# VectorE adds the halves of z's squares, and ScalarE writes the normalised embedding as scale and bias

**Profile.** The page is one execution under the profiler, slowest core; times in us unless marked ns, Lnnn a source line. Parts: engine busy times, 40 slices in busy tenths (PEclk is TensorE's granted clock), DMA queues, the critical chain, the costliest instruction groups (busy, mean ns, idle before and its releaser), DMA issues.

```text
span 384.8 us, 4989 instructions
## 1 busy us (share of the span) xinstructions
PE 366.3 (95%) x1744; PEld 277.9 (72%) x1744; DVE 317.7 (83%) x588; ACT 225.2 (59%) x372; POOL 36.3 (9%) x35
## 2 busy tenths in 40 slices
PE   0989999999999999999999999999999999999995
PEld 0555454556687978657887988875688988888884
DVE  0179999989998999996868899987766567899895
ACT  3215864445436399766543389985326148799990
POOL 5210500000105300001002010010001010010000
PEclk9999999999999999999999999999999999999999
DMA  4590200030000100000010000000010000000002
GB/s 123 188 423 20 56 0 0 3 109 1 2 0 14 43 0 1 2 1 2 0 56 1 2 0 0 0 3 1 0 56 0 2 0 2 0 3 0 0 29 82
DMA packets 4392, 11.76 MB, mean 31 GB/s; under 512 B 1040, under 2 KB 1424, under 8 KB 3984
## 3 DMA queue, kind: packets, MB, share of 16 engines
q1 hardware_dynamic: 3600, 9.34, 6.4%
q0 software_dynamic: 768, 2.11, 2.0%
HBM read 9.35 MB, written 2.10 MB: 30 GB/s over the span
## 4 chain that ended last, share of the span: by engine, by line
PE 81%; issue 8%; DVE 5%; POOL 2%; ACT 1%; DMA 1%; POOLq 0%; DVEq 0%; ACTq 0%
PE pf L1876 16%; PE pa L1876 12%; PE pa L1869 10%; PE pf L2073 10%; PE pf L2053 6%; PE pf L1869 5%; PE pa L1988 5%; PE pa L2073 3%; PE pa L1882 2%; PE pa L1919 2%; PE pf L1988 2%; PE pa L1961 1%; PE pf L2002 1%; PE pf L1882 1%; POOL rs L410 1%
## 5 line engine op out<-in xcount | busy, mean ns | idle before, releaser
L2073 PE MATMUL pf<-wf,ring 128*128 128x256 f32 x192 | 44.0, 380 | 0.0
L2073 PEld LDWEIGHTS pf<-wf,ring 128*128 128x128 f32 x192 | 36.0, 190 | 5.4 <-issue 0.5
L2053 PE MATMUL pf<-w_hi,ring_r 128*128 128x256 f32 x132 | 24.5, 282 | 0.0
L559 ACT ACTIVATE sact<-pf 128x512 f32<-128x512 f32 (+1 forms) x18 | 10.8, 598 | 23.1 <-PE pf L1876 22.9
L1876 PE MATMUL pf<-fx_hi,wup_lo 128*128 128x512 f32 x66 | 21.3, 403 | 0.0
L2053 PE MATMUL pf<-w_lo,ring_r 128*128 128x256 f32 x72 | 20.5, 290 | 0.7 <-DVE ring_r L1235 0.7
L603 ACT ACTIVATE ring<-ring_i 128x512 f32<-128x512 int32 x24 | 14.9, 627 | 10.0 <-DVE ring_i L1292 9.9
L2053 PEld LDWEIGHTS pf<-w_hi,ring_r 128*128 128x128 f32 x132 | 20.7, 188 | 0.0
L1876 PE MATMUL pf<-fx_lo,wup_hi 128*128 128x512 f32 x66 | 20.7, 394 | 0.0
L1876 PE MATMUL pf<-fx_hi,wup_hi 128*128 128x512 f32 x66 | 20.7, 395 | 0.0
L416 POOL TENSOR_TENSOR msz<-msz,vecs 128x4 f32<-128x4 f32 x4 | 4.8, 1200 | 163.5 <-ACT msz L542 163.5
(11 more groups left out here) (297 smaller groups left out, 977.7 us busy)
## 6 DMA issues: line engine op xcount, KB each, us to landing
out<-resid SPq DMA_DIRECT2D x8, 256.0 KB, 2.0
wup_lo_raw<-w_up SPq DMA_DIRECT2D x1, 1408.0 KB, 7.9
wf_lo_raw<-w_f SPq DMA_DIRECT2D x1, 1024.0 KB, 11.3
wf<-w_f SPq DMA_DIRECT2D x1, 1024.0 KB, 4.8
wqkv_lo_raw<-w_qkv SPq DMA_DIRECT2D x1, 768.0 KB, 4.0
w_lo_raw<-w SPq DMA_DIRECT2D x1, 768.0 KB, 9.3
wmix<-w_mix SPq DMA_DIRECT2D x1, 512.0 KB, 5.0
wexp_lo_raw<-w_exp SPq DMA_DIRECT2D x1, 256.0 KB, 2.8
```

The source lines that it names most:

```text
L2053: mm = nc.tensor.matmul(ps[:, c0:c0 + D], x[:, j, cols], w[:, j, :], start=False, stop=(j == UP - 1 and p == 1), skip_group_check=True)
L2073: mm = nc.tensor.matmul(FPS[c][t // 2][:, (t % 2) * D:(t % 2 + 1) * D], F[c].hq[:, g % 4, t * P:(t + 1) * P], wf2[:, g, :], start=(g == 0 ...
```

**Old kernel.**

| what | value |
|---|---|
| median of three runs | 386.36 us (385.98 to 386.91) |
| profiled execution, its own time | 386.57 us |
| its span in the trace | 384.8 us |
| PE (TensorE) busy | 366.3 us, 95% |
| DVE (VectorE) busy | 317.7 us, 83% |
| ACT (ScalarE) busy | 225.2 us, 59% |
| POOL (GpSimd) busy | 36.3 us, 9% |
| chain that ended last | PE 81%, issue 8%, DVE 5% |

**Computes.**

```python
h = embedding(x) + routed_correction(x)          # per token, 256 wide
y = (h - mean(h)) / sqrt(var(h) + 1e-5)          # _layernorm, "y" in the kernel
n = rmsnorm(y, norm1_w)                          # feeds convolution, queries, keys, values
z = y + gmix * local + (1 - gmix) * attn         # mixed output of convolution and attention
ms = mean(square(z), axis=-1)
h2 = z * rsqrt(ms + 1e-6) * norm2_w              # feeds the gated feed-forward w1, w2, w3
h = h + z + ffn(h2)
h = h + fixed_point_ffn(layernorm(h))            # piecewise linear GELU, rounded to 1/256
```

**Change tried.** The sum of squares: VectorE adds the two halves of the squares into the first one, and TensorE takes one product for each 128 tokens in place of two. The embedding y: VectorE works out `ys1 = -mean * rstd` in one small instruction per chunk, and ScalarE writes y as `rstd * h + ys1`, where VectorE wrote `(h - mean) * rstd`. The lists of stages of all engines are laid anew; the cut diff shows the lists only where they touch these two.

```diff
+            def token_y(c, i):                       # now on ScalarE
+                act.wait_ge(ys_ok, c + 1)
+                if c >= 2:
+                    act.wait_ge(yT_ps, 2 * BEFORE[c] + 2)
+                for t in (2 * i, 2 * i + 1):
+                    nc.scalar.activation(A[c].y[:, t * D:(t + 1) * D], H[c][:, t * D:(t + 1) * D], ACT.Identity,
+                                         scale=rs1[:, c % 2, t, 0:1], bias=ys1[:, c % 2, t:t + 1]).then_inc(y_ok, 1)
...
-            def token_y(c, i):
+            def y_shift(c):
                 dve.wait_ge(rstd1_ok, c + 1)
-                for t in (2 * i, 2 * i + 1):
-                    nc.vector.tensor_scalar(A[c].y[:, t * D:(t + 1) * D], H[c][:, t * D:(t + 1) * D], mv1[:, c % 2, t, 0:1],
-                                            rs1[:, c % 2, t, 0:1], ALU.subtract, ALU.mult).then_inc(y_ok, 1)
+                nc.vector.scalar_tensor_tensor(ys1[:, c % 2, :], mv1[:, c % 2, :, 0], -1.0, rs1[:, c % 2, :, 0], ALU.mult, ALU.mult
+                                               ).then_inc(ys_ok, 1)
...
+            def z_squares(c):
+                dve.wait_ge(zsq_ok, 2 * c + 2)
+                nc.vector.tensor_tensor(F[c].zsq[:, 0, :], F[c].zsq[:, 0, :], F[c].zsq[:, 1, :], ALU.add).then_inc(zss_ok, 1)
...
             def z_square_sum(c):
-                pe.wait_ge(zsq_ok, 2 * c + 2)
+                pe.wait_ge(zss_ok, c + 1)
...
                 for t in range(TT):
-                    for k in range(KD):
-                        mm = nc.tensor.matmul(FPS[c][2][:, t:t + 1], F[c].zsq[:, k, t * P:(t + 1) * P], ones[:, 0:1],
-                                              start=(k == 0), stop=(k == KD - 1))
+                    mm = nc.tensor.matmul(FPS[c][2][:, t:t + 1], F[c].zsq[:, 0, t * P:(t + 1) * P], ones[:, 0:1], start=True, stop=True)
                 mm.then_inc(ms_ps, 1)
...
             token_norm(0)                            # GpSimd's list
+            gather(2)
             token_norm(1)
-            gather(2)
...
-            token_y(0, 0)                            # VectorE's list
-            token_y(0, 1)
...
             y_back(1, 1)                             # TensorE's list, chunk 0
-            mix_gate(1, 0)
-            z_square_sum(0)
             pe.wait_ge(exp_lo_ok, 1)
             expand(2, 0)
             expand(2, 1)
+            z_square_sum(0)
+            mix_gate(1, 0)
             z_scale(0)
```

More of the change, by code:

```diff
@@ L657, in _ @@
             gate_tanh(0, 1)
+            token_y(0, 0)
+            token_y(0, 1)
+            queries_in(1, 0)
+            queries_exp(1, 0)
             queries_in(1, 1)
             queries_exp(1, 1)
+            values_in(1, 0)
+            values_in(1, 1)
+            high_part(wup_hi, wup_raw, ld_up, up_hi_ok)
             attn_out(0, 0)
             attn_out(0, 1)
-            values_in(1, 1)
+            token_y(1, 0)
+            token_y(1, 1)
+            mix_tanh(0, 0)
             conv_tanh(1, 0)
@@ L708, in _ @@
             keys_exp(2, 1)
+            conv_tanh(2, 0)
+            conv_tanh(2, 1)
+            n_in(0, 0)
+            n_in(0, 1)
+            values_in(2, 0)
             conv_split(2, 0)
             conv_split(2, 1)
-            n_in(0, 0)
-            values_in(2, 0)
-            n_in(0, 1)
             queries_in(2, 0)
+            queries_in(2, 1)
+            values_in(2, 1)
             queries_exp(2, 0)
-            values_in(2, 1)
-            queries_in(2, 1)
             queries_exp(2, 1)
@@ L721, in _ @@
             segment_number(0, 0)
+            segment_number(0, 1)
             gelu_left(0, 0)
-            gelu_right(0, 0)
-            segment_number(0, 1)
             quantised(0, 1)
             quantised(0, 2)
+            gelu_right(0, 0)
+            segment_number(0, 2)
             gelu_left(0, 1)
             gelu_right(0, 1)
[L729 to L732, removed]
+            quantised(0, 3)
             segment_number(0, 3)
             widen(2)
-            quantised(0, 3)
+            hidden_out(0, 0)
+            local_out(2, 0)
+            hidden_out(0, 1)
             local_out(2, 1)
@@ L738, in _ @@
             gelu_right(0, 2)
+            gelu_left(0, 3)
             quantised(0, 4)
             segment_number(0, 4)
-            hidden_out(0, 1)
+            gelu_right(0, 3)
             gate_tanh(2, 0)
+            quantised(0, 5)
+            segment_number(0, 5)
             gate_tanh(2, 1)
-            quantised(0, 5)
-            gelu_left(0, 3)
-            gelu_right(0, 3)
+            hidden_out(0, 2)
+            z_square(1, 0)
             z_square(1, 1)
-            segment_number(0, 5)
-            hidden_out(0, 2)
             gelu_left(0, 4)
[L751 to L754, removed]
             gelu_right(0, 4)
             segment_number(0, 6)
+            quantised(0, 6)
+            hidden_out(0, 3)
             gelu_left(0, 5)
+            attn_out(2, 0)
+            attn_out(2, 1)
+            z_mean(1)
             gelu_right(0, 5)
             hidden_out(0, 4)
+            token_y(2, 0)
             gelu_left(0, 6)
+            gelu_right(0, 6)
             segment_number(0, 7)
+            token_y(2, 1)
             hidden_out(0, 5)
+            quantised(0, 7)
             mix_tanh(2, 0)
             mix_tanh(2, 1)
-            gelu_right(0, 6)
-            quantised(0, 7)
             gelu_left(0, 7)
-            z_mean(1)
+            token_in(3, 0)
+            token_in(3, 1)
+            hidden_out(0, 6)
             gelu_right(0, 7)
-            hidden_out(0, 6)
-            hidden_out(0, 7)
             z_split(1, 0)
             z_split(1, 1)
+            hidden_out(0, 7)
             domain_rows(3)
-            token_in(3, 0)
-            token_in(3, 1)
-            up_silu(1, 0)
             masked_split(3, 0)
             masked_split(3, 1)
-            act3_split(1, 0)
+            up_silu(1, 0)
             up_silu(1, 1)
             up_silu(1, 2)
+            act3_split(1, 0)
             act3_split(1, 1)
@@ L792, in _ @@
             norm_in(3, 1)
+            token_y(3, 0)
             conv_tanh(3, 0)
+            conv_tanh(3, 1)
             keys_in(3, 0)
@@ L810, in _ @@
             quantised(1, 0)
-            segment_number(1, 1)
-            quantised(1, 1)
             gelu_left(1, 0)
             gelu_right(1, 0)
+            segment_number(1, 1)
+            segment_number(1, 2)
             gelu_left(1, 1)
+            quantised(1, 1)
+            quantised(1, 2)
             gelu_right(1, 1)
[L817 to L820, removed]
+            widen(3)
             hidden_out(1, 0)
@@ L824, in _ @@
             hidden_out(1, 1)
+            segment_number(1, 3)
+            segment_number(1, 4)
+            quantised(1, 3)
+            quantised(1, 4)
+            local_out(3, 0)
             gelu_left(1, 3)
-            segment_number(1, 4)
-            quantised(1, 4)
-            widen(3)
+            gelu_right(1, 3)
             hidden_out(1, 2)
-            gelu_right(1, 3)
+            z_square(2, 1)
+            token_y(3, 1)
             gelu_left(1, 4)
+            gelu_right(1, 4)
+            local_out(3, 1)
+            segment_number(1, 5)
             quantised(1, 5)
[L833 to L836, removed]
+            quantised(1, 6)
             segment_number(1, 6)
-            quantised(1, 6)
-            z_square(2, 0)
-            z_square(2, 1)
+            hidden_out(1, 3)
             gate_tanh(3, 0)
-            hidden_out(1, 3)
+            gate_tanh(3, 1)
+            hidden_out(1, 4)
             gelu_left(1, 5)
             gelu_right(1, 5)
-            z_mean(2)
-            gate_tanh(3, 1)
-            hidden_out(1, 4)
+            gelu_left(1, 6)
+            gelu_right(1, 6)
             segment_number(1, 7)
             quantised(1, 7)
+            z_mean(2)
             attn_out(3, 0)
-            gelu_left(1, 6)
+            attn_out(3, 1)
             hidden_out(1, 5)
-            gelu_right(1, 6)
             gelu_left(1, 7)
-            attn_out(3, 1)
             gelu_right(1, 7)
             z_split(2, 0)
+            hidden_out(1, 6)
+            mix_tanh(3, 0)
+            mix_tanh(3, 1)
+            hidden_out(1, 7)
             z_split(2, 1)
-            mix_tanh(3, 0)
-            hidden_out(1, 6)
-            hidden_out(1, 7)
             up_silu(2, 0)
+            act3_split(2, 0)
             up_silu(2, 1)
-            mix_tanh(3, 1)
             up_silu(2, 2)
-            act3_split(2, 0)
-            up_silu(2, 3)
             act3_split(2, 1)
@@ L870, in _ @@
             act3_split(2, 2)
+            z_square(3, 1)
+            up_silu(2, 3)
+            up_silu(2, 4)
             act3_split(2, 3)
-            up_silu(2, 4)
-            z_square(3, 1)
+            act3_split(2, 4)
             up_silu(2, 5)
-            act3_split(2, 4)
             act3_split(2, 5)
@@ L921, in _ @@
             gelu_left(2, 5)
+            n_in(3, 0)
+            n_in(3, 1)
```

(260 more changed lines are left out.)

312 lines of the change are left out of this document (144 added, 168 removed).

**After the run.** Run time went down by 0.59%.

The changed kernel takes 384.08 us (median of 6 runs, 383.51 to 384.79) against 386.17 us (6 runs of before). The ratio is 0.9941 with a 95% interval of 0.9927 to 0.9954, so 2.3 us less (0.59% of 386.2), between 1.8 and 2.8.

What follows compares the result with a forecast made beforehand. TensorE was taken to bound the kernel: 386.4 us before, less 3.4 us of square-sum products, plus 0.4 us for a late addition in chunk 3, gives 383.4 us, with a range of 381.4 to 386.2 us.

Steps and rivals of the forecast that it cites:

- The direction and the cause: Whole kernel: work taken from TensorE shortens the span almost by its own length; chance 0.82 for faster by over 0.2%.
- The work removed: Sums of z's squares, four chunks: half the products go, half of 4 x 1.7 us, 3.4 us less on TensorE.
- what is given back: Chunk 3's square sum: a late VectorE addition opens a wait on TensorE, 0.4 us allowed.
- The other lists keep up: Condition for TensorE's saving to count; VectorE's additions, some 0.68 us per chunk, 2.7 us in all, lie off TensorE's busy time.
- The relief of VectorE by y: VectorE loses sixteen writes of y; helps most between 45 and 90 us, where it is busy 43.06 of 45 us.
- The way to the other side: New lists make TensorE wait for late y or additions, over 4 us in all, about 387.5 us; slower had chance 0.10.

**Why the prediction was right, and which of its steps were not.**

- **The direction and the cause were right.** It said that TensorE bounds the kernel and that halving the products that sum z's squares takes work off its chain. The main cause of the measured 2.3 us is this: the four sums went from 6.79 to 3.16 us in all. Put back alone into the changed kernel, the products cost 2.9 us (386.97 against 384.08 us). Halved alone in the kernel before, they bring 2.0 us (ratio 0.9948). The other parts without it bring nothing: y on ScalarE alone took 0.8 us more (ratio 1.0020), y and the new lists together 0.6 us more (ratio 1.0015).
- **The work removed was nearly right:** half of 4 x 1.7 us, 3.4 us, was forecast; 3.6 us was measured. For a chunk, sixteen matmul instructions with one output column took 1.68 us (1.75 in chunk 3) and eight take 0.79.
- **The term that was mis-sized is what is given back.** It allowed 0.4 us, for an addition that comes late in chunk 3. Measured are 1.3 us (3.6 - 2.3), so the time fell by two thirds of what left TensorE and not, as was said, by almost all of it. And the place was another: in the changed kernel no product waits for the addition. (With the sum halved alone in the old lists, TensorE did wait 0.6 us for it in chunk 3.) Of the 1.3 us, y and the new lists cost the 0.6 us that they show without the sum, and 0.7 us is the difference between 3.6 and the 2.9 us that the sum brings among them. That 0.7 isn't clear of noise: the 2.9 us lie between some 2.2 and 3.6, and counted from behind the start of the traces the sum brings 3.4 us. One wait that y and the new lists bring is in the trace: TensorE waits 0.5 us for VectorE's normalised rows of chunk 0, ahead of the fixed-point layer, with the sum halved or not, and did not wait before. The remainder of the 1.3 us isn't placed in single waits.
- **"The other lists keep up" held in the changed kernel, and not in every order.** It argued that VectorE's additions lie off TensorE's busy time. VectorE also corrects weights (it subtracts the rounded ones from the full ones). In the old lists three such corrections, 1.75, 3.08 and 1.75 us, stand ahead of the normalisation of z in chunk 0, and VectorE had 0.39 us to spare there; the addition took 0.60, and chunk 0 kept 0.2 of its 0.9 us. With y off VectorE as well, chunk 0 kept 0.6 us, as most of the freed time became a gap of 0.94 us in which VectorE waited for the attention output; and in the fixed-point layer the writes on ScalarE held TensorE back, so that both parts in the old lists took 385.79 us (ratio 0.9993), no gain clear of noise. The new VectorE list has one correction ahead of the normalisation, VectorE still waits 0.97 us for TensorE there, and with y on ScalarE the 0.9 us arrive in full. For the sum by itself the new lists were not needed: 2.0 us came in the old ones.
- **The relief of VectorE by y was put in the wrong stretch.** It said that the departure of sixteen writes helps most from 45 to 90 us. Only four of the sixteen stood there, 1.5 us, and VectorE's busy time in that stretch fell from 43.06 to 42.76 us. Yet in the new lists they matter: with y back on VectorE, chunk 1's four writes stand ahead of what TensorE wants next, and chunk 0's `up` starts 0.9 us later.
- **y on ScalarE is no gain by itself.** Counted in busy time it is 7 us more on an engine with room. It is worth 1.0 us in the new lists (384.74 us with VectorE writing it well ahead of its use, 384.08 in the changed kernel; 0.9968 and 0.9941 by the ratios), and costs 0.8 us in the old ones.
- **The way to the other side was real, but did not happen.** It named a list that is late with y as the danger, at 387.5 us. With y back on VectorE behind other work, TensorE waited 3.2 us for it and the kernel took 389.0 us; in the changed kernel it waits for no y.

**What to carry to other kernels.**

When the bounding engine is busy for 95% of the span, count what a change takes off it, and then look at each place for the list that would be next: here VectorE's old list had 6.6 us of weight corrections in front of the one result that TensorE wanted at once, and 3.5 us of them were for weights that are multiplied only later. Moving small work to an engine with room pays only if its next entry isn't waiting for something else; look at what stands behind the freed slot before counting it. Try the parts of a change one at a time in the old order and take them out one at a time from the new one, as their sum (2.0 less, 0.8 more, so 1.2 less) and their joint effect (0.3 less, 0.7 at most) need not agree.

**What the runs showed of the hardware that was not expected.**

- Eight equal products at the start took 4.12 to 5.65 us in the eight traces, with the same work ahead of them, as the step from 0.85 to 0.43 us for a product came at another point each time. Why it comes there isn't shown. This is 1.5 us between executions, as much as many of the differences measured here, and it is one reason why single spans (382.8 us for the changed kernel, and 382.8 us also with y back on VectorE in its early place) rank kernels worse than the timed runs do.
- The same write of y, 128x256, takes 0.59 us on ScalarE with scale and bias as columns and 0.41 us on VectorE.
